# Float16 one-hot rows of every edge group made on ScalarE instead of alternating with VectorE

**Trace summary.** How to read it: one execution, slowest core, us unless ns; L and a number is a source line. 1 busy time by engine, 2 the same in 40 slices (tenths; PEclk the granted TensorE clock), 3 DMA queues, 4 the chain that set the end, 5 groups by cost and what they waited for, 6 DMA issues and landing times. The chain is left out here.

```text
span 2768.1 us, 44830 instructions
## 1 busy us (share of the span) xinstructions
PE 2267.2 (82%) x14214; PEld 1878.4 (68%) x14219; DVE 1672.9 (60%) x2962; ACT 1105.1 (40%) x2379; POOL 997.9 (36%) x1108
## 2 busy tenths in 40 slices
PE   5797994556749963999999959899898978697885
PEld 4697883444528843999999947688797566486771
DVE  6544575999966625666666638567311477545775
ACT  3222212777843323666666622211222322424550
POOL 0677776666642002222333314000000055304655
PEclk9899997999879996999999989999799989899995
DMA  7211553000032212322425224111210010213646
GB/s 237 80 51 51 174 187 123 7 7 7 7 155 93 93 62 92 137 82 86 148 57 209 88 88 137 47 52 38 73 31 8 16 61 24 100 31 99 195 139 190
DMA packets 103619, 246.45 MB, mean 89 GB/s; under 512 B 36105, under 2 KB 40969, under 8 KB 100817
## 3 DMA queue, kind: packets, MB, share of 16 engines
q1 hardware_dynamic: 66000, 152.21, 15.8%
q0 software_dynamic: 37232, 90.62, 10.7%
q10 hardware_dynamic: 272, 2.10, 0.2%
HBM read 243.87 MB, written 79.63 MB: 117 GB/s over the span
## 5 line engine op out<-in xcount | busy, mean ns | idle before, releaser
L2889 POOL DMA_INDIRECT rec_dram<-rec,rec_place x256 | 273.1, 1067 | 88.5 <-issue 82.5
L838 PE MATMUL graph_psA<-graph_cols,graph_row 128*128 128x512 f16 x384 | 126.6, 414 | 145.5 <-DVE graph_row L811 120.1
L1933 PE MATMUL expertsA__psH<-expertsA__xh,expertsA__w1h 128*128 128x256 f32 x736 | 208.5, 283 | 9.5 <-DVE expertsA__w1l L1873 7.1
L1933 PE MATMUL expertsA__psH<-expertsA__xh,expertsA__w1l 128*128 128x256 f32 x736 | 207.6, 282 | 0.0
L1933 PE MATMUL expertsA__psH<-expertsA__xl,expertsA__w1h 128*128 128x256 f32 x736 | 207.4, 282 | 0.0
L808 DVE TENSOR_SCALAR graph_cols<-graph_number,graph_rec 128x512 f16<-128x512 f16 x384 | 179.4, 487 | 0.0
L1945 PE MATMUL expertsA__psY<-expertsA__w2h,expertsA__hh 128*128 128x512 f32 x368 | 147.9, 402 | 5.9 <-issue 5.9
L843 PEld LDWEIGHTS graph_psB<-graph_bias,graph_row 128*128 128x128 f32 x768 | 127.0, 209 | 33.8 <-issue 9.1
L747 POOL TENSOR_TENSOR graph_bias<-graph_hot,graph_rec 128x256 f32<-128x256 f16 x192 | 120.0, 625 | 81.4 <-DVE graph_hot L804 68.3
L1933 PEld LDWEIGHTS expertsA__psH<-expertsA__xh,expertsA__w1h 128*128 128x128 f32 x736 | 140.4, 191 | 11.1 <-issue 7.3
L838 PEld LDWEIGHTS graph_psA<-graph_cols,graph_row 128*128 128x128 f16 x384 | 25.8, 103 | 177.5 <-issue 175.9
(11 more groups left out here) (654 smaller groups left out, 7120.8 us busy)
## 6 DMA issues: line engine op xcount, KB each, us to landing
ys_dram<-expertsA__y SPq DMA_DIRECT2D x23, 512.0 KB, 2.8
ys_dram<-expertsB__y SPq DMA_DIRECT2D x23, 512.0 KB, 2.9
nmean_adj<-adj_dram SPq DMA_DIRECT2D x16, 512.0 KB, 3.7
av_dram<-aproj_av SPq DMA_DIRECT2D x8, 528.0 KB, 3.1
attn_v<-av_dram SPq DMA_DIRECT2D x8, 528.0 KB, 6.8
sort_owner<-key_dram SPq DMA_DIRECT2D x2, 2048.0 KB, 17.7
X<-in_x SPq DMA_DIRECT2D x1, 4096.0 KB, 33.5
rec_dram<-rec,rec_place POOLq DMA_INDIRECT x256
```

Source lines behind the costliest of these rows:

```text
L838: pe.matmul(psA[n][:, :], row16[:, n, i], cols[:, n, i], start=(i == 0), stop=(i == 1))
L1933: mm = pe.matmul(psH[(u * FC + f) % RING][:, 0:BLK], a[:, c, n], b[:, c], start=(c + k == 0), stop=(c == DC - 1 and k == 2))
L2889: pool.indirect_dma_start(out=G.rec_dram, out_offset=bass.IndirectOffsetOnAxis(ap=G.rec_place[:, j:j + 1], axis=0), in_=G.rec[:, j], in_of ...
```

**Timings so far.**

| | before |
|---|---|
| median of 3 runs | 2775.19 us (2770.97 to 2776.02) |
| profiled execution | 2769.89 us, of which the span holds 2768.1 us |
| busy, share of the span | PE 82%, PEld 68%, DVE 60%, ACT 40%, POOL 36% |
| graph stage | about 467 to 798 us of the span |

**Reference program.**

```python
# graph attention: 2048 tokens in 32 graphs of 64, eight heads
eb = edge_attr @ We + be
b_idx = edge_index[0] // n
loc_src = edge_index[0] % n
loc_dst = edge_index[1] % n
attn = attn.at[b_idx, loc_src, loc_dst].add(eb)
...
# neighbour mean of the second layer
summed = jax.ops.segment_sum(x[src], dst, num_segments=x.shape[0])
deg = jax.ops.segment_sum(jnp.ones_like(dst, dtype=x.dtype), dst, num_segments=x.shape[0])
```

**Change tried.** ScalarE makes the float16 rows of every group, from the same `far` as the float32 rows. VectorE's comparison for the even groups is gone. One semaphore takes the place of the two that TensorE waited on in turn. The columns, the additions, the matmuls and everything outside the stage are the same.

```diff
-                 "row16_even row16_odd cols_ready bias_ready g_done adj_added sums_out bias_added adj_out "
+                 "row16_ready cols_ready bias_ready g_done adj_added sums_out bias_added adj_out "
...
                 act.wait_ge(S.g_done, group_done(g - RING) + BASE)
-                if k % 2:
-                    act.activation(row16[:, k % RING], far[:, k % 2], ACT.Relu, scale=-1.0, bias=1.0
-                                   ).then_inc(S.row16_odd, 2)
+                act.activation(row16[:, k % RING], far[:, k % 2], ACT.Relu, scale=-1.0, bias=1.0
+                               ).then_inc(S.row16_ready, 1)
                 act.activation(row[:, k % RING], far[:, k % 2], ACT.Relu, scale=-1.0, bias=1.0).then_inc(S.row_ready, 1)
...
                     dve.tensor_scalar(cols[:, n, i], number16[:, :], rec[:, u, c + i, 9:10], None,
                                       ALU.is_equal).then_inc(S.cols_ready, 1)
-                    if k % 2 == 0:
-                        dve.tensor_scalar(row16[:, n, i], number16[:, 0:P], rec[:, u, c + i, 8:9], None,
-                                          ALU.is_equal).then_inc(S.row16_even, 1)
...
-                pe.wait_ge(*((S.row16_odd, g + 1 + BASE) if k % 2 else (S.row16_even, g + 2 + BASE)))
+                pe.wait_ge(S.row16_ready, g + 1 + BASE)
```

**Estimate beforehand.** The prediction took ScalarE to bound the graph stage after the change: 192 groups at 1.55 us, 297.6 us, plus about 6 us of waits give 304 us, 26 less than 330, so 2749 us, range 2739 to 2763.

**Outcome.** Run time went down by 1.4%.

The changed kernel takes 2734.49 us (median of 4 runs, 2733.72 to 2736.33) against 2775.61 us, a ratio of 0.9857 with a 95% interval of 0.9839 to 0.9874. (Timed 13 times with the experiments, the kernel before took 2777.36 us, 2769.89 to 2783.55; the ratios in the experiments are to that.)

The account below looks back on a forecast made before the run.

Parts of the forecast that it names:

- VectorE as the limit before: Graph stage before the change: VectorE sets the pace, busy 329.3 of 330.0 us, or 1.72 us a group.
- VectorE's need without the comparisons: Graph stage: without 192 row comparisons, about 51 us freed, VectorE needs some 278 us, 1.45 us a group.
- ScalarE as the new limit: Graph stage after the change: ScalarE becomes the slowest engine, 1.55 us a group against VectorE's 1.45.
- the sum for ScalarE: Graph stage: 297.6 us of ScalarE groups and about 6 us of waits, a stage of 304 us.
- its cycle, taken as 1.55 us: ScalarE in the graph stage: a group with a float16 row takes 1.55 us, 297.6 us at 192 groups.
- the 6 us left for waits that no longer hide: Graph stage: VectorE and ScalarE are close and each waits for TensorE's result; about 6 us added.
- The way to the other side: Graph stage: ScalarE keeps 70 us idle, stage 361 us, kernel 2806 us; chance of slower by over 0.2%: 0.04.

**Why the prediction was wrong, though its mechanism was right.**

The forecast was 26 us less, to 2749 us; the kernel became 41 us faster, at 2734.5. The main cause of the gain is that 192 row comparisons left VectorE, the engine that set the pace of the graph stage. Between its first and its last addition to the counts the stage went from 327.7 to 288.0 us; it does not go lower because ScalarE now sets the pace. With the comparisons put back on VectorE, into a tile that nobody reads, and ScalarE still making every float16 row, the kernel took 2778.0 us against 2777.4 for the kernel before, timed with it: the whole gain was gone.

- VectorE as the limit before, 329.3 of 330.0 us busy: right, by the same run.
- VectorE's need without the comparisons, estimated at 278 us: about right. The comparisons removed without any new work on ScalarE gave 280.1 us for the stage, 1.47 us a group, with TensorE waiting for VectorE's columns. The working was less sound than its outcome: it added the busy times of three groups of instructions to 370.0 us and left out the stage's two others, 13.1 us for the bias one-hot rows and 6.9 us for the copies of the bucket numbers. With them in it the same working (an estimate) frees 48 us in place of 51.
- ScalarE as the new limit: right. With VectorE's columns cut to half their width the kernel took 2732.1 us, as the changed kernel (2734.5), while VectorE idled 14 us before its additions; with the comparisons removed and nothing added on ScalarE it took 2726.1 us. ScalarE's new rows so cost some 8 us of what VectorE's relief is worth.
- The step that failed is the size of two terms of the sum for ScalarE. The first is its cycle, taken as 1.55 us from one group of the old trace "with hardly a pause", 297.6 us for 192 groups. In the changed kernel it is 1.50 us in most groups and 1.518 us on the mean (188 steps, from 468.15 to 753.61 us), 6 us less over 192. There was a pause in the group that was read: from the first distance to the first row it was 0.76 us in most of the old kernel's groups with a float16 row (mean 0.80 over all 96); in the changed kernel it is 0.71 in most (mean 0.73 over 192). The very next group of the old trace, which has no float16 row, already shows the shorter distance, 0.71 us:

```profile
625.66 0.68 ACT L773 ACTIVATE graph_far<-iota,graph_rec 128x128 f32<-128x128 f32 x2
626.37 0.42 ACT L780 ACTIVATE graph_row<-graph_far 128x256 f32<-128x256 f32 x1
```

  VectorE's load is not the reason: with VectorE as loaded as before, and a float16 row in every group, the mean was also 0.73; with the old alternation and VectorE relieved it was still 0.80. The pause goes with the alternation; what in it holds ScalarE for those 0.05 us, no run shows.
- The second mis-sized term is the 6 us left for waits that no longer hide. ScalarE waited for another engine twice in the changed kernel's stage; all but 0.7 of those 13.6 us came before the first group. ScalarE makes its rows two groups ahead, and nothing it needed after that came noticeably late. These two terms make some 11 of the 15 us between 2749 and 2734. Of the rest, about 2 us is the end of the stage, where ScalarE has no rows left to make and the last additions follow faster (1.508 us a group over the whole stage against 1.518), and 1.4 us an earlier first addition in the profile.
- The way to the other side, that ScalarE keeps its 70 us of idle time, did not come. Most of that idle time was a wait for TensorE, which itself waited for VectorE, and it went away with the cause. The waits of the kernel before (us in total, times, longest; the longest of each came before the first group):

```profile
PE graph_psA L838 <- DVE graph_row L811: 120.1, 84, 32.2
ACT graph_sums L785 <- PE graph_psB L843: 62.4, 63, 14.4
```

**What to carry to other kernels.**

When work moves from the engine that sets the pace to one that waits for it, ask what the second one's waits are for. Here they were the first engine's lateness, and they went away with it; added as a cost they would have given a loss of 31 us in place of a gain of 41. Build the second engine's new cycle from the shortest start-to-start distances of its pieces, since a whole cycle can hold a pause that belongs to the old program: past its first groups the old trace has no cycle with a float16 row under 1.54 us, but its pieces, 0.71 us for the distances, 0.32 and 0.31 for the rows and 0.16 for the copy of the sums, add up to that. And an engine at 100% busy is not thereby the limit: relieve it and see whether the time moves.

**What the runs showed of the hardware.**

VectorE's busy time contains waiting for GpSimd. Here are one column comparison of the changed kernel beside GpSimd's weighing of the biases, a pair away from it, and one comparison of the run with columns of half the width:

```profile
549.62 0.61 POOL L747 TENSOR_TENSOR graph_bias<-graph_hot,graph_rec 128x256 f32<-128x256 f16 x1
549.86 0.52 DVE L807 TENSOR_SCALAR graph_cols<-graph_number,graph_rec 128x512 f16<-128x512 f16 x1
...
706.71 0.60 DVE L807 TENSOR_SCALAR graph_cols<-graph_number,graph_rec 128x512 f16<-128x512 f16 x2
...
619.87 0.61 POOL L747 TENSOR_TENSOR graph_bias<-graph_hot,graph_rec 128x256 f32<-128x256 f16 x1
619.91 0.65 DVE L808 TENSOR_SCALAR graph_cols<-graph_number,graph_rec 128x256 f16<-128x256 f16 x1
```

The first comparison ends at 550.38 us, 0.15 us after the weighing; the last ends at 620.56, 0.08 us after it. This holds throughout. In the kernel before, 198 of the 384 comparisons took 0.33 to 0.35 us, and the other 186 took 0.42 to 0.76; every one of the 186 ended 0.15 us after the end of a GpSimd instruction, a weighing 134 times and an addition to `BIAS` 52 times. In the changed kernel the same is true of 167 out of 167 long ones. With half the columns 128 comparisons took 0.27 to 0.28 us, and all the 256 longer ones ended 0.08 us after a GpSimd instruction. This even distance reads as a comparison that stands still until GpSimd's instruction is over and then does its work; no run took GpSimd's work away to test it. The float32 additions, which read one operand from the accumulator `psA`, took 0.67 us with or without a weighing beside them (kernel before: 69 with over 0.3 us of overlap, 74 with none). The Trainium skill, GPSIMD Engine Reference, section Specifications, says that GpSimd shares its memory interfaces with VectorE, and that VectorE's instructions in a 2-port mode or with two inputs in SBUF contend for them. The trace agrees as far as it goes: the comparisons stretch, the additions don't. In which mode the comparisons run, no trace shows.

This is why VectorE showed no idle time after the change although it was not the limit. Against the run with the comparisons removed and nothing added to ScalarE, where the same columns and copies of bucket numbers were busy for 164.6 and 12.2 us, they were busy for 165.9 and 18.1 in the changed kernel: 7.2 us more, in a stage that is 7.9 us longer. VectorE spent what it had to spare in waiting for GpSimd; 45 of the 48 copies ended 0.02 us after a GpSimd instruction. It is also why half-width columns fell only from 165.9 to 154.3 us of busy time: the wait does not shrink with the width. The Trainium skill, Perfetto Trace Analysis, section Identifying the Most-Contended Engine, takes the engine with the highest occupancy as the one to optimize first. Here that was VectorE, with 240.0 of 240 us against ScalarE's 231.9, and optimizing it gave nothing; the measurement decides.
